# Values ahead of scores, one iteration later, in the two attention loops of a transformer layer pair

### Which function is being tuned?

```python
def attn_a(x, gamma, beta, w_qkv):             # x: (8, 2048, 1024), 16 heads of 64
    xn = layernorm(x) * gamma + beta
    q, k, v = heads(xn @ w_qkv.T)
    sim = where(causal_mask, -big, (q / 8) @ k.T)
    return merge(softmax(sim) @ v)

def attn_b(x, w_qkv, w_proj, b_proj):          # the same without a mask
    q, k, v = heads(x @ w_qkv.T)
    return merge(softmax((q / 8) @ k.T) @ v) @ w_proj.T + b_proj

def ffn(x, w_gate, w_up, w_down):              # inner size 4096; int8 activations, ternary weights
    return bitlinear(silu(bitlinear(x, w_gate)) * bitlinear(x, w_up), w_down)

x = x + attn_a(layernorm(x), ...)
x = x + ffn(layernorm(x), ...)
x = x + attn_b(layernorm(x), ...)
x = x + ffn(layernorm(x), ...)
```

### What does the change do?

In an iteration of either loop the value matmuls are issued ahead of the scores, no longer behind them, and `value_due` gives a value matmul to an iteration later than that of its own tile at the earliest. The last iteration still takes all that is left. Through `value_due` the normalisation on VectorE moves too.

```diff
@@ value_due
     out, norm, v, soonest = [[] for _ in kts], {}, 0, 0
     for t in range(len(kts)):
-        while v <= t and len(out[t]) < 2:
+        while v < t and len(out[t]) < 2:
             if kts[v] == 0:
                 if t < max(v + 2, soonest):
                     break
@@ tensor_prog, attn
                 for t in range(nt):
                     c, i = divmod(t, nb)
+                    for u in vdue[t]:
+                        value(u)
                     for (u, before) in scores[t]:
                         score(u, before)
-                    for u in vdue[t]:
-                        value(u)
                     if c + 1 == NPAIR:
```

### Where does the old version spend its time?

The page is one execution under the profiler, slowest core; times in us unless marked ns, Lnnn a source line. Parts: engine busy times, 40 slices in busy tenths (PEclk is TensorE's granted clock), DMA queues, the critical chain, the costliest instruction groups (busy, mean ns, idle before and its releaser), DMA issues.

```text
span 3463.1 us, 62467 instructions; the slowest of 8 cores (3399.2 to 3463.1 us)
## 1 busy us (share of the span) xinstructions
PE 3024.3 (87%) x18848; PEld 1429.9 (41%) x18848; DVE 2153.4 (62%) x3096; ACT 1755.7 (51%) x3134; POOL 340.8 (10%) x224
## 2 busy tenths in 40 slices
PE   3877788887899999996878988889997899999998
PEld 1334344444344444443324444444444444444443
DVE  3465566677578565642688677786664367675642
ACT  3668655556345343321326677776675344343421
POOL 0111366662000000000000000000000000000000
PEclk9979898887999999998988899998788999999999
DMA  7555466675645554557000000000201445464645
GB/s 202 161 174 160 123 202 191 181 212 167 206 161 177 175 179 169 183 164 219 7 7 2 8 8 8 8 2 1 56 32 68 152 140 177 140 219 140 201 152 189
DMA packets 127964, 443.38 MB, mean 128 GB/s; under 512 B 15264, under 2 KB 15520, under 8 KB 127264
## 3 DMA queue, kind: packets, MB, share of 16 engines
q1 hardware_dynamic: 109024, 366.50, 32.8%
q0 software_dynamic: 18624, 72.88, 8.0%
HBM read 395.16 MB, written 58.72 MB: 131 GB/s over the span
## 4 chain that ended last, share of the span: by engine, by line
PE 59%; DVE 14%; issue 11%; ACT 10%; DMA 5%; DVEq 1%; ACTq 0%; POOL 0%; SPq 0%; POOLq 0%
PE PA L589 11%; PE PA L530 7%; PE PB L823 6%; PE PB L782 6%; PE PA L823 6%; PE PA L611 6%; PE PB L555 6%; PE PA L782 5%; DVE mx L1269 4%; ACT E L1015 3%; ACT sil L1062 3%; PE PB L523 2%; DVE rm L1452 2%; DVE tgb L1481 2%; PE PB L648 2%
## 5 line engine op out<-in xcount | busy, mean ns | idle before, releaser
L1015 ACT ACTIVATE E<-PA 128x512 bf16<-128x512 f32 (+3 forms) x1664 | 886.2, 578 | 411.4 <-PE PA L611 191.5
L1269 DVE TENSOR_REDUCE mx<-PB 128x2 f32<-128x1024 f32 (+3 forms) x780 | 886.2, 1157 | 271.3 <-PE PB L555 192.9
L611 PEld LDWEIGHTS PA<-Vp,E 128*128 128x128 bf16 x6272 | 394.0, 106 | 292.7 <-issue 171.7
L611 PE MATMUL PA<-Vp,E 128*128 128x65 bf16 x6272 | 461.7, 206 | 55.3 <-DVE OQ L1292 34.1
L782 PE MATMUL PB<-xT,WGU 128*128 128x512 bf16 x2048 | 452.7, 383 | 10.6 <-DVE HP L1492 5.4
L589 PE MATMUL PA<-QA,KA 65*128 65x512 bf16 (+1 forms) x832 | 361.4, 454 | 73.0 <-ACT E L1015 62.7
L589 PE MATMUL PA<-QB,KB 128*128 128x512 bf16 (+1 forms) x832 | 307.6, 385 | 81.2 <-ACT E L1015 73.1
L555 PE MATMUL PB<-KA,QA 64*128 64x512 bf16 (+3 forms) x780 | 328.2, 421 | 35.9 <-DVE mx L1269 34.2
L555 PE MATMUL PB<-KB,QB 64*128 64x512 bf16 (+3 forms) x780 | 330.2, 423 | 0.0
L530 PE MATMUL PA<-actT,WQK 128*128 128x512 bf16 x1024 | 322.7, 414 | 5.2 <-ACT QB L963 2.1
L782 PEld LDWEIGHTS PB<-xT,WGU 128*128 128x128 bf16 x2048 | 200.9, 99 | 260.3 <-issue 29.7
(11 more groups left out here) (164 smaller groups left out, 3081.5 us busy)
## 6 DMA issues: line engine op xcount, KB each, us to landing
WGU<-wgu_t SPq DMA_DIRECT2D x254, 512.0 KB, 3.6
WD<-wd_t SPq DMA_DIRECT2D x128, 512.0 KB, 3.6
win<-wg POOLq DMA_DIRECT2D x35, 512.0 KB, 4.9
X<-x SPq DMA_DIRECT2D x8, 2048.0 KB, 11.3
win<-wu POOLq DMA_DIRECT2D x32, 512.0 KB, 4.7
win<-wd POOLq DMA_DIRECT2D x32, 512.0 KB, 4.9
wgu_t<-wtr SPq DMA_DIRECT2D x64, 256.0 KB, 3.4
win<-wu SPq DMA_DIRECT2D x32, 512.0 KB, 4.6
```

What stands on the lines that cost most here:

```text
L611: mm = pe.matmul(OV[:, j, 0:65], E[t % NE][:, j * 128:(j + 1) * 128], V4[:, kt, 2 * c + hl, 0:65], start=(kt == 0 and j == 0), stop=last, ...
L1015: act.activation(E[t % NE][:, c0:512], RB[bank_of["S", t]][:, c0:512], AF.Exp, scale=0.125).then_inc(S["exp"], 1)
L1269: dve.tensor_reduce(mx4[:, qt, :, ch], ps[:, :, 0:w], AXX, ALU.max).then_inc(S["aread"], 1)
```

### What were the times without the change?

| | |
|---|---|
| time, median of 3 runs | 3539.33 us (3442.52, 3539.33, 3680.86) |
| profiled execution | 3464.73 us |
| span of its slowest core | 3463.1 us (all cores 3399.2 to 3463.1) |
| TensorE busy | 3024.3 us, 87% |
| VectorE busy | 2153.4 us, 62% |
| ScalarE busy | 1755.7 us, 51% |
| mean granted TensorE clock, core 7 | 0.913 of full speed |

### What did the forecast say?

TensorE was taken to bound the kernel, busy 715 of 800 us in the second attention loop. Some 15 us gained less 10 lost gave 5 us, 0.15%: 3534 us, between 3445 and 3590.

### Faster or slower?

Slower: a run takes 1.6% more time than it did.

The changed kernel is slower: the ratio to the kernel before is 1.0155, with a 95% interval from 1.0106 to 1.0203. The medians of eight executions each are 3611.12 us against 3543.24 us; several executions of both kernels had one die at a lower clock than the other, the ratio leaves them out (the three that stay of the changed kernel took 3499.58 to 3510.31 us), and the profiled execution of the changed kernel (3561.51 us) had this on cores 0 to 3, so what follows reads cores 4 to 7.

A forecast was written before the change was run, and what follows sets the result against it.

The forecast's parts named there:

- the change would stay within 2%: Whole kernel: time within 2% of the kernel before, chance 0.85; faster by over 2% 0.08, slower by over 2% 0.07.
- its sign: Whole kernel: slightly faster, 5 us gained, 0.15%.
- TensorE's matmuls and the weight loads that show between them stay the same: TensorE, attention loops: same matmuls and exposed weight loads; values to scores takes 0.12 us, values to maxima 0.21 us.
- waits of scores for an exponential hardly move: TensorE, second attention loop: score waits that end with an exponential, 45.7 us of 800, should hardly move.
- some 15 us of value matmuls waiting for their own exponential go: Both loops: value matmuls no longer wait for their own tile's exponential, 8.9 us of 400 and 1.7 us; some 15 us gained.
- the later place of the normalisation costs about 10 us: Next group's first value matmul waits longer for VectorE's normalisation: about 7 us in the second loop, 2 to 3 in the first.
- maxima might wait longer for VectorE to free their banks, 73 us: Maxima come 0.28 us earlier; if a third of 780 pairs waited that long, 73 us added, 3612 us; rows speak against it.

### Why was the prediction wrong?

The main cause of the loss is that VectorE's normalisation of a group (one head, 512 queries) comes too late for the next group's first value matmul, in both attention loops. The change put it behind one more iteration's maxima in VectorE's order, and moved the value matmuls ahead of the scores besides. Its start slipped from 1.22 to 1.91 us behind the last value matmul of its group, and TensorE's waits for it grew from 37 to 93 us per core (means of cores 4 to 7, as are all figures of the loops here). With the normalisation moved one iteration earlier in VectorE's order, and nothing else, the changed kernel went from 1.0155 to 0.9999 of the time before. With it moved one iteration later, and nothing else, the kernel before went to 1.0379.

Which half of the change brings how much is less clear. TensorE's new order alone, with the value schedule as before, made the ratio 1.0168, with waits for the normalisation of only 58 us; the later schedule alone made it 1.0022, with 67 us. Why the order alone costs as much as both is not shown. What is shown is that order and schedule together cost nothing once the normalisation is early.

The prediction was 3534 us, 0.15% faster, between 3445 and 3590 us; the median was 3611.12 us and the ratio 1.0155, which makes 3594 us of the 3539.33 us that the forecast started from. The forecast that the change would stay within 2% held by this ratio, though its interval reaches to 1.0203; its sign did not.

- That TensorE's matmuls and the weight loads that show between them stay the same: right. The steps from scores to values, from values to maxima and from maxima to the next scores were 0.22, 0.22 and 0.32 us (medians, core 4, second loop); now scores to maxima, maxima to values and values to scores take 0.31, 0.32 and 0.13 us, 0.76 us either way. Busy time less what the low clock adds is 1119 us in the loops before and 1111 us after, and with an early normalisation the two orders take the same time, 1.0002 and 0.9999.
- That waits of scores for an exponential hardly move, and that some 15 us of value matmuls waiting for their own exponential go: about right. On core 4 the first went from 133.3 to 118.3 us and the second from 20.4 to 0.2 us, but 14.7 us came up before the projections, which wait for the same exponential.
- That the later place of the normalisation costs about 10 us: this is the step that failed. The mechanism was named, a maximum more ahead of it and a score less behind it, but the term was mis-sized by counting only the missing score, 0.22 to 0.38 us, at the 25 ends of groups in 800 us that already waited. A reduction takes 1.2 us, and of the one more that was named 0.38 is found on average (1.44 in place of 1.06 between the last value matmul and the normalisation); the start slips by 0.69 us. Ends of groups that had not waited now do: 93 waits in place of 44 on core 4. The waits grew by 56 us in the mean of four cores.
- That maxima might wait longer for VectorE to free their banks, 73 us: it was given as the way to slower, and it was the wrong one. These waits fell, from 37.7 to 19.7 us on core 4. The sum behind the 73 us was high as well: of the 780 pairs of maxima 724 are in the loops, and a pair now starts 0.31 us behind its scores where it started 0.43 us behind them, so it moves up by 0.12 us; 0.28 us is the duration of the value matmuls, whose end overlaps with what follows.
- TensorE's clock had no term in the sum, which put it at nothing without a reason, and it is where most of the time went. Idle time in the loops grew by only 8 us, as the other waits shrank while that for the normalisation grew; time at 1.2 GHz grew from 392 to 511 us, which costs 55 to 60 of the 60 us by which the loops are longer.

How the clock goes with the waits is seen in stretches of 4 us of the changed kernel, core 4, around a wait of 2.91 us for the normalisation that ends at 444.38 us (busy time of PE, PEld, DVE, ACT, POOL; then the granted clock):

```profile
436.00:440.00 4.00, 3.88 (x47) 2.10 (x45) 3.62 (x5) 2.89 (x7) 2.08 (x1) 0.97 0.84 285
440.00:444.00 4.00, 1.05 (x7) 0.33 (x6) 3.21 (x5) 1.68 (x4) 4.00 (x3) 0.88 0.77 229
444.00:448.00 4.00, 3.62 (x27) 1.60 (x28) 2.78 (x5) 1.19 (x2) 2.62 (x2) 0.50 0.35 129
448.00:452.00 4.00, 4.00 (x35) 2.04 (x34) 2.81 (x4) 1.47 (x3) 2.63 (x1) 0.76 0.65 215
452.00:456.00 4.00, 2.97 (x25) 1.17 (x22) 2.97 (x3) 2.56 (x6) 2.85 (x1) 1.00 0.51 179
...
448.00:450.00 2.00, 2.00 (x14) 0.90 (x13) 1.60 (x2) 0.60 (x1) 2.00 (x1) 0.53 0.72 203
450.00:452.00 2.00, 2.00 (x26) 1.13 (x24) 1.21 (x3) 0.88 (x2) 0.63 (x1) 1.00 0.58 226
```

TensorE is busy for 1.05 of 4 us, and then runs at 0.50, the level of 1.2 GHz, where 3.62 us of busy time hold 27 matmuls; before the pause 3.88 us held 47. The last two rows split the stretch from 448 us: the clock is back at 1.00 from 450 us on, and two busy microseconds then hold 26 matmuls where they held 14. The Trainium skill, TensorE: Matmul & The Clock Gate, Part 1: The HAM clock gate, says that "the default state is throttled, and activity releases the throttle"; this stretch agrees, with 0.50 behind the pause and 1.00 again once TensorE had been busy.

That later normalisation makes both parts of the loss is shown: with it alone later, the loops had 59 us more of idle time and 181 us more at 1.2 GHz. That the clock follows from the length of the waits alone is not shown. With the new order and an early normalisation the waits were shorter than in the kernel before (19 against 37 us), and time at 1.2 GHz was still 44 us more (436 against 392); what it saved in idle time, 34 us, went mostly there and into the rest. This stays open.

### What carries over to other kernels?

Where one schedule table drives two engines, moving work by one iteration moves the other engine's part as well: look for what now stands ahead of the instruction that releases the next group, and count its full duration (here a 1.2 us reduction), not the work that it displaces. If an order has to move, move the release with it; here one index brought the whole 1.5% back. And where TensorE is near its limit, price a new wait twice, as idle time and as the stretch at the low clock that may follow it.

### What did the runs show of the hardware?

TensorE's idle time can stay nearly equal while its time at the low clock grows (from the kernel before to the changed one, in the two loops): 248 and 256 us idle, 392 and 511 us at 1.2 GHz. Waits need not be long for a share of low clock: in 800 us of the second loop of the changed kernel, core 7, the longest wait listed is 1.4 us, and the granted clock is 0.86. And the cost does not follow the sum of the waits on one cause: 9, 19 and 37 us of waits for the normalisation go with ratios of 1.0002, 0.9999 and 1, but 58, 67, 93 and 123 us with 1.0168, 1.0022, 1.0155 and 1.0379, which is neither in proportion nor in order.
